# A hybrid layer on eight cores: work moved to GpSimd, the states' sum turned back early, and new instruction orders

### What is the reference?

```python
x = x + attention(layernorm(x)) @ W_proj   # 16 heads, 64 landmarks, pseudo-inverse in 6 iterations
x = x + ffn(layernorm(x))                # FFT, sparse weights, inverse FFT, bias
x = x + mamba(layernorm(x))
x = x + ffn(layernorm(x))
# mamba, per sequence: 256 time steps, 256 channels, 16 states
x_, res = split(x @ W_in);  u = silu(conv4(x_) + conv_b)
delta, Bm, Cm = split(u @ W_x);  delta = softplus(delta @ W_dt + b_dt)
state[t] = exp(delta[t] * A) * state[t-1] + (delta[t] * u[t]) * Bm[t]
y[t] = sum_n(state[t] * Cm[t]) + u[t] * D
out = (y * silu(res)) @ W_out
```

### Which lines change?

- GpSimd instead of VectorE computes delta*u and caps the exponential of the residual's gate.
- GpSimd instead of ScalarE makes three units' diagonals (units 1 and 2 of /0, unit 1 of /1, the letters G in `DRIVEN`), from a slot of their own each.
- The sums of units 0 to 6 are copied out by ScalarE after unit 6 and turned back by TensorE during the last scan, into a bank where u*D has been put and to which unit 7's products are added unturned. The gate then acts on channel-major rows, and the projection reads its result directly.
- The orders of all five queues are changed, in the early stages too. Branches for merged decays and scaled rows exist in the new code, but no order uses them. One identity product becomes a transpose.

```diff
-PE_UNITS = ((1, 2, 3, 4, 5, 6), (1, 2, 3, 4, 5, 6))
+DRIVEN = ('DGGAAAAD', 'DGAAAAAD')
+MERGED = 8
...
-        LT.0/1 LT.1/0 Yc.5/1 L_sums/0 L_sub.1/1 proj/0 LT.1/1 stats/0 L_sums/1 norm/0 fold_late/0 conv/0 x2T/0
-        v_gate/0 res/0 proj/1 res_gate/0 delta/0 stats/1 soft/0 bc/0 norm/1 decay.0/0 decay.1/0 conv/1 diag.1/0
-        v_gate/1 res/1 diag.2/0 x2T/1 res_gate/1 delta/1 duT/0 bc/1 soft/1 diag.1/1 diag.3/0 decay.0/1 diag.2/1
-        decay.2/0 duT/1 decay.1/1 decay.3/0 diag.4/0 decay.2/1 decay.4/0 decay.3/1 diag.3/1 diag.5/0 diag.4/1
-        decay.5/0 diag.6/0 decay.4/1 decay.6/0 diag.5/1 decay.5/1 diag.6/1 decay.7/0 decay.6/1 decay.7/1
-        turn_y.0/0 turn_y.1/0 out/0 turn_y.0/1 turn_y.1/1 out/1
...
+        LT.1/0 Yc.5/0 L_sub.1/1 L_sums/0 proj/0 LT.1/1 Yc.5/1 stats/0 L_sums/1 norm/0 fold_late/0 x2T/0 conv/0
+        res/0 v_gate/0 res_gate/0 proj/1 delta/0 stats/1 soft/0 bc/0 norm/1 decay.0/0 decay.1/0 conv/1 x2T/1
+        v_gate/1 diag.3/0 res/1 res_gate/1 delta/1 duT/0 bc/1 soft/1 diag.2/1 decay.0/1 diag.4/0 duT/1 decay.2/0
+        decay.1/1 diag.3/1 decay.3/0 decay.4/0 decay.2/1 decay.3/1 decay.5/0 diag.5/0 diag.4/1 decay.4/1
+        diag.6/0 decay.6/0 diag.5/1 decay.5/1 decay.6/1 diag.6/1 decay.7/0 decay.7/1 yT/0 yT/1 out/0 out/1
...
-        K_sum/0 landmarks/0 mamba_weights/0 K_sum/1 G.0/0 landmarks/1 G.0/1 G.1/0 G.1/1 G.2/0 G.2/1 G.3/0 G.3/1
-        G.4/0 G.5/0 G.4/1 pickers/0 G.5/1 ffn1/0 scan.0/0 ffn1/1 scan.1/0 scan.0/1 scan.2/0 scan.1/1 scan.3/0
-        scan.2/1 scan.4/0 scan.3/1 scan.5/0 scan.4/1 scan.6/0 scan.5/1 scan.7/0 scan.6/1
+        K_sum/0 pickers/0 landmarks/0 K_sum/1 landmarks/1 G.0/0 G.0/1 G.1/0 G.1/1 G.2/0 G.2/1 G.3/0 G.4/0 G.3/1
+        G.5/0 G.4/1 mamba_weights/0 G.5/1 cut_res/0 ffn1/0 diag.1/0 diag.2/0 du/0 cut_res/1 diag.1/1 ffn1/1
+        scan.0/0 du/1 scan.1/0 scan.0/1 scan.2/0 scan.1/1 scan.3/0 scan.2/1 scan.4/0 scan.3/1 scan.5/0 scan.4/1
+        scan.6/0 scan.5/1 scan.7/0 scan.6/1
...
-        scan.0/0 sres/1 delta/1 bc/1 soft/1 scan.1/0 drive.0/1 scan.0/1 scan.2/0 scan.1/1 scan.3/0 scan.2/1
-        scan.4/0 scan.3/1 scan.5/0 scan.4/1 scan.6/0 drive.7/0 scan.5/1 scan.7/0 scan.6/1 drive.7/1 gated/0
-        scan.7/1 hc.7/1 out/0 gated/1 ffn2/0 out/1 ffn2/1
...
+        delta/0 norm/1 soft/0 sres/0 conv/1 bc/0 cut_v/1 drive.0/0 u/1 scan.0/0 sres/1 delta/1 bc/1 soft/1
+        scan.1/0 drive.0/1 scan.0/1 scan.2/0 scan.1/1 scan.3/0 scan.2/1 scan.4/0 scan.3/1 scan.5/0 scan.4/1
+        scan.6/0 drive.7/0 scan.5/1 scan.7/0 scan.6/1 drive.7/1 scan.7/1 gated/0 hc.7/1 out/0 gated/1 ffn2/0
+        out/1 ffn2/1
...
+        sum.3/0 drive.6/0 sum.2/1 drive.5/1 sum.4/0 sum.5/0 sum.3/1 sum.4/1 drive.6/1 sum.6/0 skip/0 sum.5/1
+        turn_y/0 sum.7/0 skip/1 sum.6/1 out/0 turn_y/1 sum.7/1 g/0 out/1 g/1
...
-                for t in range(TT):
-                    mm = pe.matmul(bank(b, 3)[:, t * DI:(t + 1) * DI],
-                                   xpT[b][:, KC - 1 + t * P:KC - 1 + (t + 1) * P], win[:, DI:2 * DI],
-                                   start=True, stop=True)
+                for d in range(DT):
+                    mm = pe.matmul(bank(b, 3)[:, d * T:(d + 1) * T], win[:, DI + d * P:DI + (d + 1) * P],
+                                   xpT[b][:, KC - 1:KC - 1 + T], start=True, stop=True)
...
             def sum_states(b, k):
 
@@ -693,41 +711,56 @@
                     pe.wait_ge(S["duT_ready"], b + 1)
                 for d in range(DT):
                     for n in range(NQ):
-                        if k not in POOL_UNITS[b]:
-                            pe.wait_ge(E["last_hc"][b], NQ * d + n + 1)
-                        mm = sum_rows(b, k, d, n, k == 0 and d == 0 and n == 0,
-                                      k == NU - 1 and d == DT - 1 and n == NQ - 1)
-                if k == 0:
-
+                        if k == NU - 1:
+                            if k not in POOL_UNITS[b]:
+                                pe.wait_ge(E["last_hc"][b], NQ * d + n + 1)
+                            mm = pe.matmul(bank(b, 1)[:, d * T:(d + 1) * T], ident, hc[b][:, k % 2, d, n, :],
+                                           start=False, stop=(d == DT - 1 and n == NQ - 1))
+                            continue
+                        for t in range(TT):
+                            mm = pe.matmul(bank(b, 0)[:, t * DI + d * P:t * DI + (d + 1) * P],
+                                           hc[b][:, k % 2, d, n, t * P:(t + 1) * P], ident, is_transpose=True,
+                                           start=(k == 0 and d == 0 and n == 0 and t == 0),
+                                           stop=(k == NU - 2 and d == DT - 1 and n == NQ - 1 and t == TT - 1))
+                mm.then_inc(E["sum_ps"][b], 1)
+
+            def skip_u(b, _):
+
+                last = [j for j in range(NU) if DRIVEN[b][j] == "D"]
+                if last:
+                    pe.wait_ge(E["dBu_ready"][b], last[-1] + 1)
+                else:
+                    pe.wait_ge(S["bc_hi"], 2 * b + 2)
+                pe.wait_ge(I["wconv_ready"], 1)
+                for d in range(DT):
+                    pe.matmul(bank(b, 1)[:, d * T:(d + 1) * T], ddiag[:, d, :], u[b][:, d, :],
+                              start=(d == 0), stop=False)
+
+            def turn_y(b, _):
+
+                pe.wait_ge(S["yT_part_ready"], b + 1)
+                for t in range(TT):
+                    for d in range(DT):
+                        pe.matmul(bank(b, 1)[:, d * T + t * P:d * T + (t + 1) * P],
+                                  yT_part[b][:, t, d * P:(d + 1) * P], ident, is_transpose=True,
+                                  start=False, stop=False)
+
+            def project_out(b, _):
+                pe.wait_ge(S["yT_part_ready"], b + 1)
+                for t in range(TT):
+                    pe.matmul(bank(b, 0)[:, t * C:(t + 1) * C], x2T[b][:, t * P:(t + 1) * P], ident, is_transpose=True,
+                              start=(t == 0), stop=False)
+                for d in range(DT):
+                    pe.wait_ge(S["ym_ready"], DT * b + d + 1)
                     for t in range(TT):
-                        for d in range(DT):
-                            mm = pe.matmul(bank(b, 0)[:, t * DI + d * P:t * DI + (d + 1) * P],
-                                           u[b][:, d, t * P:(t + 1) * P], ddiag[:, d, :], start=False, stop=False)
-                mm.then_inc(E["sum_ps"][b], 1)
-
-            def turn_y(b, t):
-
-                pe.wait_ge(S["ymT_ready"], TT * b + t + 1)
-                for d in range(DT):
-                    mm = pe.transpose(bank(b, 3 - t)[:, d * P:(d + 1) * P],
-                                      ymT[b][:, t, d * P:(d + 1) * P], ident)
-                mm.then_inc(S["ymT_ps"], 1)
-
-            def project_out(b, _):
-                for t in range(TT):
-                    pe.matmul(bank(b, 1)[:, t * C:(t + 1) * C], x2T[b][:, t * P:(t + 1) * P], ident,
-                              start=(t == 0), stop=False)
-                for t in range(TT):
-                    pe.wait_ge(S["ym_ready"], TT * b + t + 1)
-                    for d in range(DT):
-                        mm = pe.matmul(bank(b, 1)[:, t * C:(t + 1) * C], ym[b][:, d, t * P:(t + 1) * P], wout[:, d, :],
+                        mm = pe.matmul(bank(b, 0)[:, t * C:(t + 1) * C], ym[b][:, d, t * P:(t + 1) * P], wout[:, d, :],
                                        start=False, stop=(d == DT - 1 and t == TT - 1))
                 mm.then_inc(S["out_ps"], 1)
 
...
-            def y_out(b, t):
-
-                act.wait_ge(S["ymT_ps"], TT * b + t + 1)
-                copy(ym[b][:, :, t * P:(t + 1) * P],
-                     bank(b, 3 - t)[:, 0:DI].rearrange("p (d t) -> p d t", t=P)).then_inc(S["ym_ready"], 1)
...
+            def yT_out(b, _):
+
+                act.wait_ge(E["sum_ps"][b], NU - 1)
+                copy(yT_part[b][:, :, :], bank(b, 0).rearrange("p (t d) -> p t d", t=TT)
+                     ).then_inc(S["yT_part_ready"], 1)
...
+            def delta_u(b, _):
+
+                pool.wait_ge(S["delta_ready"], b + 1)
+                pool.tensor_tensor(du[b][:, :, :], delta[b][:, :, :], u[b][:, :, :], ALU.mult).then_inc(S["du_ready"], 1)
+
+            def cut_res(b, _):
+
+                pool.wait_ge(S["re_ready"], b + 1)
+                pool.tensor_scalar(rgate[b][:, :, :], rgate[b][:, :, :], LN_MOST, None, ALU.min).then_inc(S["re_cut"], 1)
...
+            def diagonal(b, k):
+
+                pool.wait_ge(S["bc_hi"], 2 * b + 1)
+                before = slot_user(b, "G", k, 3)
+                if before is not None:
+
+                    pool.wait_ge(E["dBu_ready"][b], before + 1)
+                pool.tensor_tensor(gdiag[b][among(b, "G", k) % 3].rearrange("p t n c -> p (t n) c"),
+                                   ident.unsqueeze(1).broadcast_to([P, TT * NQ, P]),
+                                   spread(bG[b][:, NQ * TT * k:NQ * TT * (k + 1)], P), ALU.mult
```

(98 more changed lines are left out.)

76 lines of the change are left out of this document (40 added, 36 removed).

### What did one profiled run look like?

One profiled execution on the slowest core, in us unless ns is written; L12 is line 12 of the kernel. 1 busy time (PEld: TensorE's weight loads), 2 busy tenths in 40 slices (PEclk: granted clock), 3 DMA queues, 4 the chain that ended last, 5 costly groups with the idle time before them and its releaser, 6 DMA issues.

```text
span 148.5 us, 3951 instructions; the slowest of 8 cores (147.8 to 148.7 us)
## 1 busy us (share of the span) xinstructions
PE 135.4 (91%) x1601; PEld 110.7 (75%) x1601; DVE 121.2 (82%) x213; ACT 92.1 (62%) x231; POOL 61.6 (42%) x57
## 2 busy tenths in 40 slices
PE   6899999999999999999998857966999999987991
PEld 2497876889979798778777545855798889975890
DVE  1659999477479984798878898999996999999973
ACT  3345894156225177055477999799999999941021
POOL 8000562027472470810000000606798899998000
PEclk9999999999999999999999999999999999999999
DMA  5784600000000000000000061026824652100011
GB/s 99 152 227 102 105 11 0 4 2 4 4 4 0 4 4 0 4 4 0 4 0 0 4 166 48 2 69 117 229 50 111 169 105 72 12 0 0 0 35 35
DMA packets 8049, 7.29 MB, mean 49 GB/s; under 512 B 2496, under 2 KB 5728, under 8 KB 8032
## 3 DMA queue, kind: packets, MB, share of 16 engines
q1 hardware_dynamic: 7888, 6.99, 20.5%
q10 hardware_dynamic: 144, 0.07, 0.3%
HBM read 6.76 MB, written 0.29 MB: 47 GB/s over the span
## 4 chain that ended last, share of the span: by engine, by line
PE 65%; DVE 13%; POOL 9%; ACT 7%; issue 4%; DVEq 0%; POOLq 0%
PE PS L505 18%; POOL arena L1075 9%; PE PS L661 8%; PE PS L683 5%; PE PS L397 3%; DVE arena L1352 3%; PE PS L542 3%; PE PS L458 3%; PE PS L468 3%; PE PS L548 3%; PE PS L390 2%; ACT arena L961 2%; DVE spe L1268 2%; PE PS L487 1%; PE PS L627 1%
## 5 line engine op out<-in xcount | busy, mean ns | idle before, releaser
L1075 POOL TENSOR_TENSOR arena<-arena,c_ring 128x1024 f32<-128x1024 f32 x15 | 35.2, 2362 | 32.5 <-DVE arena L1352 30.7
L1352 DVE TENSOR_TENSOR_SCAN arena<-arena,PS 128x1024 f32<-128x1024 f32 x16 | 35.9, 2277 | 1.6 <-PE PS L661 1.5
L505 PEld LDWEIGHTS PS<-work 64*64 64x64 f32 x832 | 27.2, 133 | 4.7 <-issue 4.0
L505 PE MATMUL PS<-work 64*64 64x72 f32 x832 | 29.1, 224 | 0.1
L961 ACT ACTIVATE arena<-delta,negA 128x255 f32<-128x255 f32 x64 | 26.4, 498 | 0.0
L1060 POOL TENSOR_TENSOR work<-work 128x576 f32<-128x576 f32 (+1 forms) x12 | 14.7, 1228 | 25.9 <-DVE work L1185 23.5
L661 PE MATMUL PS<-arena 128*128 128x256 f32 x96 | 22.9, 385 | 1.6 <-DVE arena L1352 1.6
L661 PEld LDWEIGHTS PS<-arena 128*128 128x128 f32 x96 | 17.3, 190 | 4.6 <-issue 2.5
L683 PE MATMUL PS<-tb,arena 128*128 128x128 f32 x128 | 16.6, 276 | 0.7 <-POOL arena L1075 0.7
L797 ACT ACTIVATE work<-work 128x576 f32<-128x576 f32 (+1 forms) x12 | 7.2, 609 | 15.4 <-DVE work L1193 13.5
L683 PEld LDWEIGHTS PS<-tb,arena 128*128 128x128 f32 x128 | 14.2, 140 | 2.8 <-POOL arena L1075 1.7
(11 more groups left out here) (185 smaller groups left out, 234.9 us busy)
## 6 DMA issues: line engine op xcount, KB each, us to landing
c_ring<-c_dram SPq DMA_DIRECT2D x16, 256.0 KB, 5.9
df<-in_dft SPq DMA_DIRECT2D x1, 320.0 KB, 4.2
xin<-in_L_attn_a_x SPq DMA_DIRECT2D x2, 128.0 KB, 2.5
win<-in_L_attn_b_W_in SPq DMA_DIRECT2D x1, 256.0 KB, 6.5
convw_b<-in_L_attn_b_conv_w SPq DMA_DIRECT2D x1, 256.0 KB, 7.0
xT<-in_xT SPq DMA_DIRECT2D x2, 128.0 KB, 4.1
out_x<-m_xn SPq DMA_DIRECT2D x2, 128.0 KB, 1.9
wqkv<-in_L_attn_a_W_attn SPq DMA_DIRECT2D x1, 192.0 KB, 4.5
```

The costliest lines, as they stand in the source:

```text
L505: mm = pe.matmul(pairs(b)[h, q, c0:ZC], lhs[b][h, q, 0:NL], rhs[b][h, q, c0:ZC], start=True, stop=True)
L1075: pool.tensor_tensor(hc[b][:, k % 2].rearrange("p d n t -> p d (n t)"), hst[b][:, k % 2].rearrange("p d n t -> p d (n t)"), c_ring[b][:, k ...
L1352: dve.tensor_tensor_scan(flat(hst[b][:, k % 2]), flat(dA[b][:, k % 2]), flat(driven(b)), 0.0, ALU.mult, ALU.add).then_inc(E["h_ready"][b], 1)
```

### What were the times without the change?

| what | before |
|---|---|
| median of 3 runs | 151.41 us (151.35 to 153.22) |
| the profiled execution's own time | 151.84 us |
| its span, slowest core | 148.7 us (8 cores: 147.8 to 148.7) |
| TensorE busy | 135.4 us, 91% |
| VectorE busy | 121.2 us, 82% |
| ScalarE busy | 92.1 us, 62% |
| GpSimd busy | 61.6 us, 42% |

### What did the forecast say?

The bound was a chain of waits through ScalarE and VectorE, then TensorE, then from 118 us GpSimd's C products. Savings of 0.8 + 0.4 + 0.7 + 0.7 + 0.5 + 1.2 = 4.3 us gave 147.1 us, 144.9 to 150.2 in 8 of 10 cases.

### Faster or slower?

Slower: a run takes 1.4% more time than it did.

| what | before | after |
|---|---|---|
| median time, the same chips | 152.31 us | 153.87 us |
| ratio after to before | | 1.0141 (95%: 1.0104 to 1.0178) |
| the profiled execution's own time | 151.84 us | 153.73 us |
| its span, slowest core | 148.7 us | 151.9 us |
| spans of the 8 cores | 147.8 to 148.7 us | 149.4 to 151.9 us |

The kernel became 1.4% slower, where 147.1 us, 3% faster, was forecast. The ratio leaves disturbed executions out, which the medians do not; it is the number to use.

The account below looks back on a forecast made before the run.

Parts of the forecast that it names:

- this diagonal ahead of the first product: GpSimd makes /1's diagonal before its first C product, so VectorE's cap of delta should escape its stretch; counted 0.7 us.
- the strongest way to a slower kernel: GpSimd's first C product 2.1 us late, three VectorE stretches (5.4 us): 154.6 us; slower by over 2% had 0.06.
- One ScalarE diagonal off the path: Ahead of /1's first gate, four ScalarE copies (1.17 us) go and a 0.3 us copy replaces them; 0.8 us saved.
- The residual's cap off VectorE: On the chain before the scans, GpSimd does this cap beside VectorE; 0.4 us saved.
- Delta*u off VectorE: On the chain before the scans, GpSimd computes delta*u beside VectorE; 0.7 us saved.
- u*D moved off TensorE's stretch: In the TensorE stretch, one of two u*D products (1.06 us) moves behind unit 6's sums; 0.5 us counted.
- The end: At the kernel's end, transposes (0.61 us) and copies behind the gate (0.66 us) leave the path; 1.2 us in all.

### Why was the prediction wrong?

**The main cause of the measured outcome.** The new GpSimd order put the first C product behind a diagonal that waits for the second sequence's B rows. GpSimd idled for 3.05 us, the product started at 97.7 us instead of 93.8, and two things followed. The product ran beside VectorE's last step of the second sequence's B rows, which took 2.45 us in place of 0.48, and the second scan behind it started 9.9 us after the first. TensorE had to wait for that step too, and on two cores, the slowest among them, its clock fell to 0.50 between 101 and 108 us. With that diagonal moved behind the product, and all else of the change kept, the kernel took 150.20 us, 0.9926 of before, against 1.0141 for the change: 2.1% hangs on it. There the second scan starts 7.9 us after the first on cores whose clock stays up, and from the second scan on those cores need the same 46.8 us as in the change: 2.0 us are the late second scan. The clock costs the two cores that it hits there 1.8 us more (48.6 us). With bf16 fillers in TensorE's waits in place of the move no core lost the 1.8 us, and the kernel took 152.54 us (1.0081), 1.3 us less than the change.

**The step that failed.** The prediction saw this diagonal ahead of the first product and counted it as a gain: the product would no longer run beside VectorE's cap of delta, which had been stretched from 0.42 to 2.19 us, for 0.7 us less. The cap did take 0.43 us; but the product then ran beside another VectorE instruction, with both inputs in SBUF, which took the 2.45 us. An operation moved out of one neighbour's way ran into another's. And the late product was priced at nothing in the sum of the forecast, and so was a fall of TensorE's clock. The prediction named "GpSimd holds its first C product until /1's B rows are there" as the strongest way to a slower kernel, right in kind, but slower by over 2% had a chance of 0.06, and 1.4% was measured. That its 154.6 us lie near the 153.87 measured is in part luck: it was made of three stretches of VectorE and a late product, where there was one stretch, and the clock, which it didn't have. Taking the stretch away while the product came later still (by moving delta*u ahead of the product) gave 155.56 us, 2.8% slower than before, with all eight cores at the lower clock for a time: there TensorE's supply was the limit.

Moving the diagonal doesn't bring the forecast back: 150.20 us are 3.1 us above it. Of its sum 2.6 us lay ahead of the second scan; with the product in time that scan starts at 98.2 to 99.4 us, against 98.4 to 99.2 us before.

**The other terms.**
- One ScalarE diagonal off the path, 0.8 us: not realised. Another diagonal took the place between the first gate and the second one's exponential, so that exponential came at 91.4 us after 90.2. The copies ahead of the gate had delayed it by 0.35 us only, as VectorE's cap ended at 88.58 us and the gate started at 88.94.
- The residual's cap off VectorE, 0.4 us: not seen as a gain. It takes 1.49 us on GpSimd (0.42 on VectorE), and ScalarE stood idle for 1.61 us behind it. Putting it back on VectorE alone gave 153.98 us, no difference: the new ScalarE order then made the first scan wait for it, by some 2 us.
- Delta*u off VectorE, 0.7 us: seen in the trace, not tried by itself. The second scan starts straight behind delta, and GpSimd does it meanwhile in 1.27 us.
- u*D moved off TensorE's stretch, 0.5 us: right in size where the first product is in time (with u*D back the times are 0.9% or 1.4 us longer, but the cores with the clock up only 0.6 us). But the prediction took the whole move as a gain. For the first sequence the products filled a wait of TensorE: in the kernel before with the new end alone, their move brought the clock down on seven of eight cores (152.47 us; 150.78 us with them in place).
- The end, 1.2 us: not in the span. The transposes (0.61 us) and copies (0.66 us) left, but the unturned last sum takes 1.89 us, where the transposes of a unit take 1.04, and starts behind the first sequence's projection and the partial sums turned back. From the start of the second sequence's last C product to that of the last layernorm's output it is 7.3 us with the new end alone, 6.8 before. The new end with u*D in place is 0.4% faster than before by the time, but 0.2 us longer from the first scan to the last layernorm's output; what is gained lies outside the instructions' span, and this wasn't explained.

The Trainium skill, "TensorE: Matmul & The Clock Gate", section "What's actually happening", states that throttled is the default and activity releases it. The runs agree: fillers changed where the clock was down, and products moved out of a wait brought it down. The prediction has no word on the clock, whose row was all nines before. With the new end it hung on 1.06 us of products in one wait; whether it does in the kernel before itself wasn't tried.

Left open: why the clock falls on some cores and not on others with the same waits; what makes the part of the time outside the span longer for the kernel before (2.2 to 3.1 us, against 1.8 for the change), which hides about 1 us of the loss in the times; and why the input landed later on two cores of one execution.

### What carries over to other kernels?

When an operation goes to another engine's queue, look first at what it waits for and what then stands behind it in that queue: a small diagonal that waits 3 us holds a product that all others live on. Look next at TensorE's waits: work that stands in them costs nothing there and may be what keeps its clock at full speed. Check by core, since the slowest one sets the time. And if VectorE and GpSimd collide, moving the collision is no gain: list which VectorE instructions lie under GpSimd's new place, those with two SBUF inputs (0.48 to 2.45 us here) and caps like delta's (0.42 to 2.19 us).

### What did the runs show of the hardware that was not expected?

- The same wait of TensorE, 1.64 us long with 1.06 us of products ahead of it, kept the clock on all cores; at 2.53 us it was lost on seven of eight, for 3 to 7 us. The eighth had the same wait and kept it.
- A fall of the clock costs by where it falls: from 101 to 108 us it cost two cores 1.8 us, from 96 to 103 us, with VectorE as the engine waited for, it cost another nothing.
- A cap (`tensor_scalar`, 128x512 fp32) takes 0.42 us on VectorE and 1.49 us on GpSimd, 3.5 times as long, while a product of the same size takes 0.69 us on VectorE and 1.04 to 1.27 us on GpSimd, 1.5 to 1.8 times as long.
- Adding a unit's products through the identity, unturned (8 instructions of 256 columns), took 1.89 us; as transposes (8 of 128 columns) it takes 1.04 us.
- The time outside the slowest core's span was 2.2 to 3.1 us for the kernel before in all executions but one and 1.7 to 2.0 us for all others but the one with fillers (1.7 to 2.6).
